# A state-space stage: one projection of x with the convolution on VectorE, B and C ahead of the second half's rates, and the first diagonals on GpSimd

### What does this kernel compute?

```python
xp = x @ in_w + in_b
x_z, gate = jnp.split(xp, 2, axis=-1)
x_conv = jax.lax.conv_general_dilated(x_z, conv_w, window_strides=(1,), padding='SAME', dimension_numbers=('NWC', 'WIO', 'NWC'), feature_group_count=d_inner) + conv_b
x_conv = jax.nn.silu(x_conv)
Bm = x_conv @ B_w + B_b
Cm = x_conv @ C_w + C_b
dt = jax.nn.softplus(x_conv @ dt_w + dt_b)
dA = jnp.exp(dt[..., None] * A[None, None])
dB = dt[..., None] * Bm[..., None, :]
# scan over time: h = dA * h + dB * x;  y = sum(h * C)
y = y + x_conv * Dp
y = y * jax.nn.silu(gate)
return y @ out_w + out_b
```

### Which lines change?

x is projected once, with the plain weights. ScalarE copies the projection to `u` and, scaled by half of tap 1 and with a bias, to `convh`. VectorE adds the other three taps by one fused multiply-add each, shifted in time. The gate's projection stands directly behind that of x. The projection of B and C stands ahead of the second half of dt; ScalarE copies the gate and makes `skip` earlier; and VectorE splits C ahead of dt and u. GpSimd makes the diagonals of state 0. A one-element exp stands behind the last ln. In the earlier stage the load of the taps and their multiplication into the weights are gone.

```diff
+                pool.wait_ge(bT_set, 1)
+                for half in range(2):
+                    part = batches[half]
+                    pool.tensor_tensor(diag[:, 0, part, :], bcast_mid(cm.ident, B // 2), bcast_last(bT[:, part, 0], S),
+                                       ALU.mult).then_inc(first_diag, 1)
...
-                def convolve(c, h):
-                    out = bank(c, h).rearrange("p (b t) -> p b t", t=S)
-                    for n, k in enumerate((1, 0, 2, 3)):
-                        shift = k - 1
-                        to = slice(max(0, -shift), S - max(0, shift))
-                        at = slice(max(0, shift), S + min(0, shift))
-                        w = cm.taps[:, k * DI + c * 128:k * DI + c * 128 + 128]
-                        mm = nc.tensor.matmul(out[:, :, to], w, cm.xT[:, batches[h], at], start=n == 0,
-                                              stop=n == TAPS - 1, skip_group_check=True)
-                    mm.then_inc(conv_mm, 1)
+                def project_x(c, h):
+                    nc.tensor.matmul(bank(c, h), cm.col("l2a_in_w")[:, c * 128:c * 128 + 128],
+                                     cm.xT[:, batches[h], :].rearrange("p b t -> p (b t)"), start=True,
+                                     stop=True).then_inc(x_mm, 1)
 
                 def project_gate(c, h):
                     nc.tensor.matmul(acc_ps[c][:, halves[h]], cm.col("l2a_in_w")[:, (CH + c) * 128:(CH + c + 1) * 128],
                                               part_of(xc, k, h), start=k == 0, stop=k == CH - 1)
                     mm.then_inc(dt_mm, 1)
 
+                def project_bc(h):
+                    pe.wait_ge(gate_copied, CH + h + 1)
+                    for k in range(CH):
+                        mm = nc.tensor.matmul(acc_ps[1][0:32, halves[h]], cm.col("l2a_bc_w")[:, k * 32:k * 32 + 32],
+                                              part_of(xc, k, h), start=k == 0, stop=k == CH - 1)
+                    mm.then_inc(bc_mm, 1)
+
                 for c, h in by_half:
-                    convolve(c, h)
+                    project_x(c, h)
+                for c, h in by_chunk:
+                    project_gate(c, h)
                 pe.wait_ge(xc_set, CH)
                 for m in range(CH):
                     project_dt(m, 0)
-                for c, h in by_chunk:
-                    project_gate(c, h)
+                project_bc(0)
                 pe.wait_ge(xc_set, 2 * CH)
+                project_bc(1)
                 for m in range(CH):
                     project_dt(m, 1)
-                pe.wait_ge(gate_copied, 2 * CH)
-                for h in range(2):
-                    for k in range(CH):
...
-                    pe.wait_ge(diag_set, 2 * s + half + 1)
+                    if s:
+                        pe.wait_ge(diag_set, 2 * (s - 1) + half + 1)
+                    else:
+                        pe.wait_ge(first_diag, half + 1)
...
-                pe.wait_ge(dt_set, 2 * CH)
                 for n in range(2):
+                    pe.wait_ge(dt_set, 2)
                     pe.wait_ge(uT_set, n + 1)
                     inputs(n)
+                pe.wait_ge(dt_set, 2 * CH)
...
-                for i, (c, h) in enumerate(by_half):
-                    act.wait_ge(conv_set, i + 1)
+                def copy_x(i):
+                    c, h = by_half[i]
+                    act.wait_ge(x_mm, i + 1)
+                    rows = bank(c, h).rearrange("p (b t) -> p b t", t=S)
+                    nc.scalar.activation(u[:, c, batches[h], :], rows, ACT.Identity, bias=in_b[:, c:c + 1]).then_inc(x_set, 1)
+                    act.wait_ge(prep_set, 1)
+                    nc.scalar.activation(convh[:, c, batches[h], :], rows, ACT.Identity, bias=mid_b[:, c:c + 1],
+                                         scale=half_taps[:, c, 1:2]).then_inc(mid_set, 1)
+
+                def sigmoid(i):
+                    c, h = by_half[i]
+                    act.wait_ge(tap_set, 3 * i + 3)
                     nc.scalar.activation(turned[:, c, batches[h], :], convh[:, c, batches[h], :],
                                          ACT.Tanh).then_inc(tanh_set, 1)
+
+                def copy_gate(i):
+                    c, h = by_chunk[i]
+                    act.wait_ge(gate_mm, i + 1)
+                    nc.scalar.activation(gate[:, c, batches[h], :], acc_ps[c][:, halves[h]].rearrange("p (b t) -> p b t", t=S),
+                                         ACT.Identity, bias=gate_b[:, c:c + 1], scale=0.5).then_inc(gate_copied, 1)
 
                 def exponentials(h):
                     for m in range(CH):
                         nc.scalar.activation(low[:, m, batches[h], :], low[:, m, batches[h], :],
                                              ACT.Exp).then_inc(exp_set, 1)
 
-                exponentials(0)
-                act.wait_ge(prep_set, 1)
-                for i, (c, h) in enumerate(by_chunk):
-                    act.wait_ge(gate_mm, i + 1)
-                    nc.scalar.activation(gate[:, c, batches[h], :], acc_ps[c][:, halves[h]].rearrange("p (b t) -> p b t", t=S),
-                                         ACT.Identity, bias=gate_b[:, c:c + 1], scale=0.5).then_inc(gate_copied, 1)
-                exponentials(1)
-                act.wait_ge(exp_set, 2 * CH)
-                for c, h in by_chunk:
+                def logarithm(i):
+                    c, h = by_chunk[i]
+                    act.wait_ge(exp_set, 2 * CH)
                     nc.scalar.activation(low[:, c, batches[h], :], low[:, c, batches[h], :], ACT.Ln,
                                          bias=1.0).then_inc(ln_set, 1)
+
+                copy_x(0)
+                copy_x(1)
+                sigmoid(0)
+                copy_x(2)
+                sigmoid(1)
+                copy_x(3)
+                sigmoid(2)
+                copy_gate(0)
+                copy_gate(1)
+                sigmoid(3)
+                copy_gate(2)
+                copy_gate(3)
                 for c in range(CH):
                     nc.scalar.activation(skip[:, c, :], cm.ident, ACT.Identity,
                                          scale=cm.col("l2a_Dp")[:, c:c + 1]).then_inc(skip_set, 1)
+                exponentials(0)
+                exponentials(1)
+                logarithm(0)
+                logarithm(1)
                 act.wait_ge(bT_mm, 1)
                 nc.scalar.activation(bT[:], acc_ps[0][:, 0:B * ST].rearrange("p (b s) -> p b s", b=B),
                                      ACT.Copy).then_inc(bT_set, 1)
+                logarithm(2)
+                logarithm(3)
+                nc.scalar.activation(one_decay[:], cm.eps[:, 0:1], ACT.Exp, scale=0.0).then_inc(table_set, 1)
...
-                scale_ident(0, 0)
-                scale_ident(0, 1)
...
-                step(nc.vector.tensor_tensor(taps_b[:], taps[:, :, 0:TAPS], bcast_last(in_b[:, 0:CH], TAPS), ALU.mult))
-                step(nc.vector.tensor_reduce(full_b[:], taps_b[:], AX.X, ALU.add))
-                step(nc.vector.tensor_tensor(full_b[:], full_b[:], taps[:, :, TAPS], ALU.add))
-                step(nc.vector.tensor_scalar(taps_b[:], taps_b[:], 0.5, None, ALU.mult))
-                step(nc.vector.tensor_copy(right_b[:, :, 0], taps_b[:, :, 3]))
-                step(nc.vector.tensor_tensor(right_b[:, :, 1], taps_b[:, :, 2], taps_b[:, :, 3], ALU.add))
-                step(nc.vector.tensor_copy(left_b[:], taps_b[:, :, 0]))
+                step(nc.vector.tensor_scalar(half_taps[:], taps, 0.5, None, ALU.mult))
+                step(nc.vector.tensor_tensor(mid_b[:], half_taps[:, :, 1], in_b[:, 0:CH], ALU.mult))
+                step(nc.vector.tensor_tensor(mid_b[:], mid_b[:], half_taps[:, :, TAPS], ALU.add))
                 nc.vector.tensor_scalar(gate_b[:], in_b[:, CH:2 * CH], 0.5, None, ALU.mult).then_inc(prep_set, 1)
                 nc.vector.tensor_copy(sel[:], bcast_last(cm.col("sel32")[0:96, :], 128)).then_inc(sel_set, 1)
 
-                for i, (c, h) in enumerate(by_half):
-                    dve.wait_ge(conv_mm, i + 1)
-                    rows = convh[:, c, batches[h], :]
-                    nc.vector.tensor_scalar(rows, bank(c, h).rearrange("p (b t) -> p b t", t=S), full_b[:, c:c + 1], 0.5,
-                                            ALU.add, ALU.mult).then_inc(conv_read, 1)
-                    dve.wait_ge(conv_read, i + 1)
-                    nc.vector.tensor_scalar(rows[:, :, 0:1], rows[:, :, 0:1], left_b[:, c:c + 1], None,
-                                            ALU.subtract).then_inc(left_set, 1)
-                    dve.wait_ge(left_set, i + 1)
-                    nc.vector.tensor_tensor(rows[:, :, S - 2:S], rows[:, :, S - 2:S], bcast_mid(right_b[:, c, :], B // 2),
-                                            ALU.subtract).then_inc(conv_set, 1)
+                def convolve(i):
+                    c, h = by_half[i]
+                    dve.wait_ge(x_set, i + 1)
+                    dve.wait_ge(mid_set, i + 1)
```

(73 more changed lines are left out.)

### What did one profiled run look like?

One profiled execution on the slowest core, in us unless ns is written; L12 is line 12 of the kernel. 1 busy time (PEld: TensorE's weight loads), 2 busy tenths in 40 slices (PEclk: granted clock), 3 DMA queues, 4 the chain that ended last, 5 costly groups with the idle time before them and its releaser, 6 DMA issues. The chain is left out here.

```text
span 1270.8 us, 18482 instructions
## 1 busy us (share of the span) xinstructions
PE 892.2 (70%) x6172; PEld 586.3 (46%) x6172; DVE 970.9 (76%) x2503; ACT 633.3 (50%) x1350; POOL 249.7 (20%) x383
## 2 busy tenths in 40 slices
PE   4956667666786224255988949889978725898977
PEld 2533434333554123244885523666645314566644
DVE  5899999935656799996357855888868497898844
ACT  4767878722443322255215723787447420566642
POOL 2330000001000000000012230399522032242111
PEclk9985555557998655677998979899979866899998
DMA  6000000001455111111100000000000000000000
GB/s 218 2 1 0 1 1 1 1 17 50 94 132 126 42 35 35 35 35 41 45 1 1 2 1 0 1 1 1 2 1 2 1 0 1 1 2 2 2 2 17
DMA packets 26623, 30.12 MB, mean 24 GB/s; under 512 B 1185, under 2 KB 23073, under 8 KB 25506
## 3 DMA queue, kind: packets, MB, share of 16 engines
q1 hardware_dynamic: 26530, 28.95, 8.2%
HBM read 19.50 MB, written 9.44 MB: 23 GB/s over the span
## 5 line engine op out<-in xcount | busy, mean ns | idle before, releaser
L2070 PEld LDWEIGHTS l2a_b_ps<-l2a_diag,l2a_uT 128*128 128x128 f32 x512 | 64.9, 194 | 29.1 <-issue 16.6
L2070 PE MATMUL l2a_b_ps<-l2a_diag,l2a_uT 128*128 128x128 f32 x512 | 69.5, 280 | 6.4 <-DVE l2a_convh L2281 5.3
L2811 PE MATMUL l1w_mem_ps<-l1a_rows,pack 128*128 128x64 f32 x16 | 4.8, 391 | 85.6 <-DVE l1a_rows L2918 85.6
L2958 DVE MATCH_REPLACE8 l1w_minus<-pack,l1w_minus 128x129 f32<-128x129 f32 (+39 forms) x264 | 64.5, 263 | 0.0
L2950 DVE MAX8 pack<-l1w_minus 128x8 f32<-128x129 f32 (+37 forms) x332 | 59.7, 259 | 0.2
L2802 PE MATMUL l1w_mix_ps<-l1a_rows,pack 128*128 128x264 f32 (+7 forms) x58 | 28.0, 652 | 36.0 <-DMA l1a_rows<-scores_dram 24.6
L623 ACT ACTIVATE l3a_l3x_probT<-l3a_l3x_turn_ps 128x512 f32<-128x512 f32 x64 | 38.2, 596 | 22.6 <-PE l3a_l3x_turn_ps L500 21.9
L500 PE MATMUL l3a_l3x_turn_ps<-pack,l3a_l3x_prob 128*128 128x128 f32 x256 | 40.7, 282 | 10.3 <-ACT l3a_l3x_probT L623 5.7
L2811 PEld LDWEIGHTS l1w_mem_ps<-l1a_rows,pack 128*128 128x128 f32 x16 | 3.9, 286 | 89.9 <-DVE l1a_rows L2918 89.4
L1174 ACT ACTIVATE l0x_prob<-l0x_dist,l0x_last_mx 128x128 f32<-128x128 f32 x128 | 38.2, 386 | 11.7 <-DVE l0x_last_mx L1361 11.7
L774 DVE TENSOR_REDUCE l3a_l3x_mx<-l3a_l3x_scores 128x8 f32<-128x1024 f32 x32 | 39.0, 1220 | 6.3 <-PE l3a_l3x_scores L485 6.3
(11 more groups left out here) (600 smaller groups left out, 2739.7 us busy)
## 6 DMA issues: line engine op xcount, KB each, us to landing
scores_dram<-l1p_dots SPq DMA_DIRECT2D x8, 924.0 KB, 7.0
l1a_rows<-scores_dram SPq DMA_DIRECT2D x5, 1056.0 KB, 4.8
l1a_rows<-scores_dram SPq DMA_DIRECT2D x24, 132.0 KB, 3.6
scores_dram<-l1p_dots SPq DMA_DIRECT2D x8, 132.0 KB, 3.6
pack<-in_pack SPq DMA_DIRECT2D x1, 761.5 KB, 9.5
pack<-in_pack SPq DMA_DIRECT2D x2, 321.5 KB, 6.7
pack<-in_pack SPq DMA_DIRECT2D x1, 612.0 KB, 11.4
pack<-in_pack SPq DMA_DIRECT2D x1, 576.0 KB, 10.4
```

The source lines that it names most:

```text
L2070: mm = nc.tensor.matmul(bx_ps(n)[:, j * S:(j + 1) * S], uT[:, c, b, :], diag[:, s % 2, b, :], start=True, stop=True)
L2958: nc.vector.match_replace(out=neg[:, i, 0:keys[i]], in_to_replace=low[:, i, :], in_values=neg[:, i, 0:keys[i]], imm_value=LOWEST).then_inc ...
```

### How fast was the old version?

| | value |
|---|---|
| median of 3 executions | 1273.95 us (1272.87 to 1278.31) |
| the profiled execution's own time | 1272.61 us |
| its span in the profile | 1270.8 us |
| busy: TensorE, VectorE, ScalarE, GpSimd | 892.2 (70%), 970.9 (76%), 633.3 (50%), 249.7 (20%) us |
| stage `l2a`: first instruction, first scan, last scan of the GpSimd units | 762.46, 805.17, 904.2 us |

### Faster or slower?

The edit hardly moved the run time (-0.46%).

| | before | after |
|---|---|---|
| median | 1277.33 us (8 runs, 1272.87 to 1282.63) | 1270.3 us (8 runs, 1268.85 to 1275.09) |
| ratio, 95% interval | | 0.9954 [0.9936, 0.9973] |
| profiled execution, its span | 1272.61, 1270.8 us | 1269.06, 1267.3 us |
| busy: TensorE, VectorE, ScalarE, GpSimd | 892.2, 970.9, 633.3, 249.7 us | 885.5, 972.4, 635.2, 251.7 us |

The kernel is 0.46% faster, with 0.27% to 0.64% as the interval. On the median before that is 5.9 us, with 3.4 to 8.2; the two medians themselves are 7.0 us apart.

What follows compares the result with a forecast made beforehand. The opening was taken as a serial chain, VectorE pacing from B and C's eviction to the first scan. Inputs 5.1 us earlier, 2.7 after a 2.4 us low-clock cost; middle 4 us off 1273.5 gave 1269.5 us, range 1266.0 to 1273.0.

Steps and rivals of the forecast that it cites:

- VectorE's steps for the convolution: Stage's opening: eleven VectorE steps, 0.69 us plus 0.03 between, before the second xc tile; first dt product near 775.7, not 778.9.
- The last xc tile: End of the convolution in the opening: set near 779.3 us instead of 781.6.
- The order of VectorE's work: From B and C to the scan: inputs at 797.6 us, 5.1 us earlier, and the first scan at 799.2.
- a second low clock ahead of B and C: TensorE dry from about 772.0 to 775.7; a low stretch of five us costs 2.4 us of work, leaving 2.7 us gain.
- the discount: Gain taken as the middle, 4 us, between 5.1 us and the 2.7 us left after the low clock.
- B and C ahead of the second half of dt: Opening: B and C, 3.4 us together after a 3.4 us dt half, complete near 782.7, ten us earlier.
- those 4.8 us: VectorE's work after B and C, up to the last u: the 12.3 us of before plus two rates (1.5 us).
- The tap weighting: Earlier stage: the dropped weighting is hidden behind TensorE and counts nothing.
- The way to slower: Low clock through both dt halves, B and C, 4.5 us and more; logarithms wait; scan near 808, 1276.5 us; slower 0.09.
- the first diagonals: Stage's opening: the first diagonals were not on the path; no gain counted.

### Why was the prediction right, and where a step of it missed?

The prediction said 1269.5 us with 1266.0 to 1273.0, a gain of 4 us on 1273.5; measured were 1270.3 us and a ratio of 0.9954, about 5.9 us, with an interval from 3.4 to 8.2. In the two profiles, the stage itself gained 5.1 us. That 1269.5 is so near to 1270.3 is in part luck: the kernel before had a median of 1277.33 us beside the changed one and not 1273.5, which is 3.8 us more, and the two medians lie 7.0 us apart and not 4, so two errors nearly cancelled. With 4 us off 1277.33 the forecast would have been 1273.3.

The marks below are in us behind the stage's first matmul. "Inputs" are the first matmuls of diagonals and uT, and the third scan is the last mark of the opening, behind which the loop is unchanged. The low clock is a granted TensorE clock of 0.50 in the profile, which is 1.2 of 2.4 GHz.

**The main cause: a shorter chain to B, C and dt.** TensorE has four products for x in place of sixteen, and the gate's four products run while it would wait for xc. With only that, and B and C in their old place behind both halves of dt, the kernel took 1268.3 us, a ratio of 0.9959 to the kernel before beside it, where the whole change has 0.9954: all of the gain, within the noise. With the gate's products put back between the halves of dt as well, it took 1272.25 us, a ratio of 0.997, and VectorE took over B and C 4.4 us later in the stage (29.36 against 24.97). The intervals of these ratios overlap, so how the gain splits is read from the profiles. At the third scan the shorter convolution gave 0.9 us (48.24 to 47.32, with GpSimd's diagonals and the early exp in it), as 2.75 us of low clock ate the most of what it saved; the gate's move gave 4.8 us more (47.32 to 42.55), 3.4 of them the four products and about 1.0 a shorter rest of TensorE, and so a shorter time at the low clock. The new order of B and C then took 0.6 us back (43.17), although the low clock struck dt without it and not with it.

**VectorE's steps for the convolution were sized well.** The prediction had eleven steps of 0.72 us ahead of the second xc tile and dt 13.2 us behind the first matmul; the profile has three of them in 2.30 us, and dt after 12.55. The last xc tile was forecast after 16.8 us and was set after 16.1. The order of VectorE's work was forecast to put the inputs at 35.1 and the first scan at 36.7 us; they came at 34.67 and 36.69.

**The step that missed by size: a second low clock ahead of B and C, put at 2.4 us and half of it taken off the gain.** In the profile after, this term was nothing: TensorE rested 3.44 us for xc, and the granted clock was 1.00 there and behind it. In three other kernels with the short convolution it fell. After rests of 2.5 us the first half of dt took 5.40 in place of 3.70 us, 1.7 us more, and after one of 6.8 us it took 6.35. With the rest filled by repeated products it took 3.70 us in both kernels tried. So the rest is the likely cause, but as an unfilled rest of 3.44 us also left 3.70, and there is one profile of each kernel, that is argued and not shown. In the same opening, the clock has cost 0 or 1.7 us: third scan at 43.17 and 44.92. Without the discount the forecast gain would have been 5.1 us, which is what the profiles show at the third scan. That match hides a smaller offset: the inputs came 5.5 us earlier than before (34.67 against 40.21), and as TensorE had rested 5.60 us ahead of u's transposes, where it had rested 2.90 before, more of the first two input groups ran at the low clock, in 3.62 us and not 3.17.

The Trainium skill, on the page "TensorE: Matmul & The Clock Gate", section "What's actually happening", says that the half clock is the array's default and that activity releases it, in a measure that runs freely and doesn't start with the kernel. The traces fit that: the same stage had 3.70 us for dt after 3.44 us of rest, and 5.40 us after 2.54 us.

**B and C ahead of the second half of dt: counted as ten us earlier, worth less than nothing in the opening.** VectorE did take them over 10.5 us earlier, but only 3.6 of that are the order's (23.46 to 19.84 us, in two kernels with TensorE's rest filled), and for it VectorE has 4.8 us more to do ahead of the last u: two of the four bias steps on dt's projection and the second half of the splitting of C. The prediction had those 4.8 us in its sum, and so came out right, but it didn't ask what the opening would be without them. With the order undone and TensorE's rest filled, the third scan came at 41.11 us in place of 43.40. The new order alone, on the kernel before, put the third scan 1.2 us later (49.47 against 48.24), and the kernel had a ratio of 1.004 [1.0013, 1.0067], some of which arose in unchanged code. What the 2.3 us are worth in the whole kernel stays open. The ratios with and without the new order are 0.9954 and 0.9959, and with the rest filled 0.9976 and 0.9959: one pair lies each way, and the intervals overlap.

**The tap weighting was hidden, as said.** With its load and multiplication put back the kernel took 1268.79 us (ratio 0.9958), and the earlier stage was as long as without them, 51.5 us.

**The way to slower did not come.** The prediction had the low clock last through both halves of dt and B and C, and the logarithms wait, with 1276.5 us; 2.8 us on its 1273.5 would be 1276.3. In the one kernel with the new order in which the low clock struck dt, it was over at about 779 us, within the first half of dt, and in the profile after, VectorE went from the last split (ended 793.05) to dt at 793.09 without a wait for the logarithms.

**Not tried:** the first diagonals on ScalarE again, and the kernel without the early exp. In the timeline after, both lie beside the chain: GpSimd's diagonals are done at 795.52, ahead of the inputs at 799.81, and ScalarE is done with its second table load at 795.28, before the first transposes end at 795.85, so at least the load no longer stands ahead of the first decay.

### What carries over to other kernels?

When a product is moved ahead to feed an engine sooner, count what that engine must now do before the output that the next stage waits for. Here B and C came 3.6 us earlier, 4.8 us of VectorE's work moved in front of u, and the third scan came 2.3 us later. Work without a waiting reader, as the gate's projection was, belongs into the time in which its engine would rest: it left the chain (3.4 us), and it kept the rest short (2.5 in place of 6.8 us). For a change of a few us in a long kernel, read the stage from its own first instruction, as its start differed by 5.6 us among profiles.

### What did the runs show of the hardware?

**Length of rest alone did not decide the clock.** Rests of 2.51 and 2.54 us ahead of dt were followed by 1.2 GHz, while one of 3.44 us left TensorE at 2.4 GHz.

**The same low stretch cost 1.6 us or nothing, by its place in the loop.** The loop's work is the same in all eight kernels. From the third scan to the last it took 100.6 to 100.7 us in five profiles (before and after among them) and 102.3 us in three: the two kernels with the short convolution, the gate ahead and the old order of B and C, and the new order on the kernel before. The stretches of these three show a low clock once in the loop, and there, between 55.8 and 60.9 us behind the third scan, their scans fall 1.6 us behind those of before and stay there. Three kernels of 100.7 us (after, the same with the tap weighting back, and the same with the rest filled) have such a stretch some ten us earlier: a scan 49.2 us behind the third comes 1.4 us late, and the next, at 52.9, is on time again. Before, and the kernel with the gate between the halves, show none. The stretches of the kernel with the old order and the filled rest (length, busy us and count of PE, PEld, DVE, ACT, POOL, granted clock, DMA share, GB/s):

```profile
857.00:859.00 2.00, 1.34 (x9) 1.19 (x10) 2.00 (x3) 1.14 (x1) 1.84 (x3) 1.00 0.00 0
859.00:861.00 2.00, 2.00 (x7) 1.35 (x6) 1.92 (x3) 0.00 (x0) 1.92 (x2) 0.51 0.00 0
861.00:863.00 2.00, 2.00 (x12) 1.85 (x12) 1.06 (x1) 0.69 (x2) 1.84 (x3) 0.64 0.00 0
```

Those 1.6 us gave back most of what the old order had gained over the new in the opening, both with the rest filled (third scan 41.11 against 43.40, last scan 143.41 against 144.07 us).

**A tiny VectorE operation waited for GpSimd.** In the changed kernel's opening, GpSimd adds a bias to x in 2.00 us, and VectorE's 128x2 product of two tensors beside it took 1.84 us, where the same kind of operation behind it took 0.16:

```profile
765.16 2.00 POOL L1976 TENSOR_TENSOR x_tok<-x_tok,pack 128x1024 f32<-128x1024 f32 x1
...
765.35 1.84 DVE L2258 TENSOR_TENSOR l2a_mid_b<-l2a_half_taps,pack 128x2 f32<-128x2 f32 x1
...
767.22 0.16 DVE L2259 TENSOR_TENSOR l2a_mid_b<-l2a_mid_b,l2a_half_taps 128x2 f32<-128x2 f32 x1
```

The Trainium skill, on the page "SBUF — State Buffer", section "SBUF: two separate sides", says that a VectorE operation with two inputs from SBUF and a GpSimd operation that reads SBUF exclude each other for a whole instruction. The trace agrees: the product ended at 767.19 us, just behind GpSimd's end at 767.16. In the kernel before, a product of that kind at the same place took 1.66 us and ended at 764.56, behind GpSimd's 764.53.

**A switch of ScalarE's table took 1.28 us and no more.** In the profile after, behind the load at 790.34 us the first Ln began at 791.63, with no further gap; the exp ahead of it had ended at 790.33.
